# Causal mask from TensorE products to a VectorE pass, with the loop over head pairs written out

## The diff under test

The loop over pairs is written out, with constants for the semaphore values. The dummy steps at its start and end are gone, and with them the fill of `prob16`. The mask is now 1024 columns wide, zero but for the last 128, so that its last `w` columns fit a step of width `w`. On diagonal steps VectorE adds it to the scores in the pass that takes the maxima: the pass writes the negated masked scores back to PSUM and their minimum to `negmax`, and ScalarE's exponential takes them with scale -1. Three weight tiles of the setup now lie in buffers that are used later.

```diff
             def turn(p, k):
 
                 a, w = 2 * steps[k]["at"], 2 * steps[k]["nb"]
-                sp.wait_ge(s["split_lo"], p * STEPS + k + 3)
+                sp.wait_ge(s["split_lo"], p * STEPS + k + 1)
...
-            sp.wait_ge(s["slots_full"], 1)
-            for k in range(-TURN_SEMS, 0):
-                a, w = 2 * steps[k]["at"], 2 * steps[k]["nb"]
-                sp.dma_start_transpose(probT[:, a:a + w, :], split_of(k, 2)).then_inc(s[f"turned{k % TURN_SEMS}"], 16)
...
                 pe.matmul(dst, qh, kh, start=True, stop=False)
-                if st["diagonal"] and half_ + nb == st["nb"]:
-                    d0 = (half_ + nb - 1) * P
-                    pe.matmul(scores[:, k % SCORE_SLOTS, d0:d0 + P], ident16[:, :], mask[:, :], start=False, stop=False)
                 pe.matmul(dst, qh, kl, start=False, stop=False)
                 return pe.matmul(dst, ql, kh, start=False, stop=True)
...
-            with pe.Fori(0, PAIRS // 2) as two:
-                for p in (two * 2, two * 2 + 1):
-                    reader = [("qn_ok", p * UNITS + 2)]
-
-                    for k in range(STEPS):
-                        nk = (k + 2) % STEPS
+            reader = [("qn_ok", 2)]
+            for p in range(PAIRS):
+                for k in range(STEPS):
+                    nk = (k + 2) % STEPS
+                    if p * STEPS + k + 2 < PAIRS * STEPS:
...
                 act.activation(prob[:, k % PROB_SLOTS, 0:w], scores[:, k % SCORE_SLOTS, 0:w], ACT.Exp,
-                               bias=negmax[:, r, part:part + 1]).then_inc(s["exped"], 1)
+                               bias=negmax[:, r, part:part + 1], scale=-1.0 if st["diagonal"] else 1.0).then_inc(s["exped"], 1)
...
-            dve.memset(prob16[:, :], 1.0).then_inc(s["slots_full"], 1)
...
                 dve.wait_ge(s["scored"], n + 1)
-                dve.tensor_reduce(negmax[:, st["unit"] % 2, st["part"]:st["part"] + 1],
-                                  scores[:, k % SCORE_SLOTS, 0:st["nb"] * P], AX.X, ALU.max, negate=True)\
-                    .then_inc(s["maxed"], 1)
+                to = negmax[:, st["unit"] % 2, st["part"]:st["part"] + 1]
+                w = st["nb"] * P
+                of = scores[:, k % SCORE_SLOTS, 0:w]
+                if st["diagonal"]:
+
+                    dve.tensor_tensor_reduce(of, of, mask[:, 1024 - w:1024], op0=ALU.add, op1=ALU.min, scale=-1.0,
+                                             scalar=-MASKED, accum_out=to).then_inc(s["maxed"], 1)
+                else:
+                    dve.tensor_reduce(to, of, AX.X, ALU.max, negate=True).then_inc(s["maxed"], 1)
```

More of the change, by code:

```diff
@@ L98, in build, with sides, finishes @@
     LAST = PAIRS * UNITS - 1
+    def sides(p, k):
+        return [(what, j) for what, j in side[k]
+                if (p < PAIRS - 1 or what != "absorb" and (what not in ("project", "turn_query") or j < UNITS))
+                and (p > 0 or j >= 0)]
+    def finishes(p, k):
+        return [(what, j) for what, j in finish[k] if p > 0 or j >= 0]
     assert STEPS % SCORE_SLOTS == STEPS % PROB_SLOTS == STEPS % TURN_SEMS == 0
     def turned_in(p, k):
-        return 16 * (p * (STEPS // TURN_SEMS) + k // TURN_SEMS + 2)
+        return 16 * (p * (STEPS // TURN_SEMS) + k // TURN_SEMS + 1)
     def split_of(k, part):
@@ L142, in build @@
         ident16 = sb("ident16", [P, P], BF16)
-        mask = sb("mask", [P, P], BF16)
+        mask = sb("mask", [P, 1024], BF16)
         cos_sb = sb("cos_sb", [P, NT, ROPE // 2], F32)
@@ L200, in build @@
         square = raw_out[:, 0, 0:4, 0:C]
+        wkva_f = qn[:, 1, 0, :, :].rearrange("p a c -> p (a c)")
+        wkva_hi = q_hi[:, 1, 0:D].rearrange("p (k c) -> p k c", k=KT)
+        wkva_lo = q_lo[:, 1, 0:D].rearrange("p (k c) -> p k c", k=KT)
         early.close()
@@ L320, in turn @@
                 a, w = 2 * steps[k]["at"], 2 * steps[k]["nb"]
-                sp.wait_ge(s["split_lo"], p * STEPS + k + 3)
-                last = max(steps[k]["users"])
-                if p * STEPS + last >= -LAG:
-                    sp.wait_ge(s["valued"], p * STEPS + last + LAG + 2)
+                sp.wait_ge(s["split_lo"], p * STEPS + k + 1)
+                last = p * STEPS + max(steps[k]["users"])
+                if last >= 0:
+                    sp.wait_ge(s["valued"], last + 1)
                 sp.dma_start_transpose(probT[:, a:a + w, :], split_of(k, 2)).then_inc(s[f"turned{k % TURN_SEMS}"], 16)
@@ L331, in _ @@
                     turn(p, k)
-                    if k < 4:
+                    if k < 4 and p < PAIRS - 1:
                         sp.wait_ge(s["absorbed"], p + 1)
-                        load_key_weights(min(p + 1, PAIRS - 1), k)
-                    elif k < 8:
+                        load_key_weights(p + 1, k)
+                    elif 4 <= k < 8:
                         sp.wait_ge(s["gmapped"], p + 1)
                         load_value_weights(p, k - 4)
[L340 to L343, removed]
+            sp.wait_ge(s["exped"], PAIRS * STEPS)
+            sp.wait_ge(s["maxed"], PAIRS * STEPS)
+            sp.wait_ge(s["q_lo_ok"], PAIRS * UNITS)
+            sp.wait_ge(s["roped"], PAIRS * UNITS)
             sp.wait_ge(s["gmap_ok"], PAIRS)
-            sp.wait_ge(s["w_split"], PAIRS + 1)
+            sp.wait_ge(s["w_split"], PAIRS)
             n = 0
@@ L408, in _ @@
                                    pattern=[[-1, P]], channel_multiplier=1).then_inc(s["ident_ok"], 1)
-            pool.affine_select(out=mask[:, :], in_=mask[:, :], compare_op=ALU.is_ge, fill=MASKED, base=0,
+            tail = mask[:, 1024 - P:1024]
+            pool.affine_select(out=tail, in_=tail, compare_op=ALU.is_ge, fill=MASKED, base=0,
                                pattern=[[-1, P]], channel_multiplier=1).then_inc(s["ident_ok"], 1)
@@ L500, in _ @@
             split_w(1)
-            first_link(None)
+            chained(None)
             split_w_low()
@@ L514, in _ @@
             pool.wait_ge(s["keys_ok"], 8)
-            rope_group(1, 1, 2, first_link)
-            assert count[0] == LEAD
-            with pool.Fori(0, PAIRS // 2) as two:
-                for p in (two * 2, two * 2 + 1):
[L520 to L526, removed]
-                    for k in range(STEPS):
[L529 to L563, removed]
+            rope_group(1, 1, 2, chained)
+            for p in range(PAIRS):
+                for k in range(STEPS):
+                    for what, j in finishes(p, k):
+                        r = j % 2
+                        if what == "least":
+                            pool.wait_ge(s["least_ok"], p * UNITS + j + 1)
+                            pool.tensor_tensor(below[:, r], negall[:, r, :, None].to_broadcast([P, 2, 2]),
+                                               negmax[:, r, 0:4].rearrange("p (a b) -> p a b", b=2),
+                                               ALU.subtract).then_inc(s["below_ok"], 1)
+                        elif what == "weigh":
+                            weigh(r, p * UNITS + j, chained)
+                        elif what == "scale":
+                            scale(r, p * UNITS + j, chained)
+                    for what, i in sides(p, k):
+                        if what == "project":
+                            rope_group(i % 2, i % UNITS, p * UNITS + i + 1, chained)
+                        elif what == "absorb":
+                            split_w(p + 2)
+                            chained(None)
+                            split_w_low()
+                        elif what == "value_map":
+                            pool.wait_ge(s["gmap_sb"], p + 1)
+                            chained(pool.tensor_tensor(gmap_hi[:, p, :], g_f[:, :], one[:, 0:1].to_broadcast([P, D]), ALU.mult))
+                            pool.tensor_tensor(gmap_lo[:, p, :], g_f[:, :], gmap_hi[:, p, :].bitcast(F32),
+                                               ALU.subtract).then_inc(s["gmap_ok"], 1)
@@ L566, in power_of @@
+            weigh(1, LAST, chained)
+            scale(1, LAST, chained)
             def power_of(dst, src, n):
@@ L741, in add_values @@
                 st = steps[k]
-                if k >= 0 and k % 6 == 0:
-                    pe.wait_ge(s["raw_ok"], p * UNITS + st["unit"] + 1)
+                if k % 6 == 0 and p * UNITS + st["unit"] > 0:
+                    pe.wait_ge(s["raw_ok"], p * UNITS + st["unit"])
                 pe.wait_ge(s[f"turned{k % TURN_SEMS}"], turned_in(p, k))
@@ L788, in _ @@
                         if nk % 6 == 0:
                             pe.wait_ge(s["q_lo_ok"], p * UNITS + steps[nk]["unit"] + 1 + UNITS * (k + 2 == STEPS))
-                        pe.wait_ge(s["exped"], p * STEPS + max(k, 1))
+                        if p * STEPS + k > 0:
+                            pe.wait_ge(s["exped"], p * STEPS + k)
                         score(nk)
-                        before = [what for what, j in side[k]] == ["project"]
-                        if not before:
```

(153 more changed lines are left out.)

40 lines of the change are left out of this document (16 added, 24 removed).

## What the kernel has to compute

```python
scores = (jnp.einsum('bshc,btc->bsht', q_lat, kv_cache) + jnp.einsum('bshr,btr->bsht', q_pe, k_pe)) * SCALE
causal = jnp.tril(jnp.ones((S, S), bool))
scores = jnp.where(causal[None, :, None, :], scores, NEG_INF)
attn = jax.nn.softmax(scores, axis=-1)
out_lat = jnp.einsum('bsht,btc->bshc', attn, kv_cache)
```

## Baseline

| | us |
|---|---|
| median of three runs | 1167.48 |
| the profiled execution | 1169.36 |
| its span | 1167.6 |
| TensorE busy (share of the span) | 1046.6 (90%) |
| VectorE busy | 899.2 (77%) |
| ScalarE busy | 791.4 (68%) |
| GpSimd busy | 568.6 (49%) |
| maxima on VectorE, 386 of them | 349.1 |

### Profiler output for the unedited kernel

One profiled execution on the slowest core, in us unless ns is written; L12 is line 12 of the kernel. 1 busy time (PEld: TensorE's weight loads), 2 busy tenths in 40 slices (PEclk: granted clock), 3 DMA queues, 4 the chain that ended last, 5 costly groups with the idle time before them and its releaser, 6 DMA issues.

```text
span 1167.6 us, 30622 instructions
## 1 busy us (share of the span) xinstructions
PE 1046.6 (90%) x11217; PEld 865.9 (74%) x11217; DVE 899.2 (77%) x1418; ACT 791.4 (68%) x1230; POOL 568.6 (49%) x996
## 2 busy tenths in 40 slices
PE   3678998999899989988999899889998997799996
PEld 2566887888678867867787788768876886677875
DVE  6667988788688877867888798778886985676674
ACT  1257887787678877867788788778886884433331
POOL 3443555455345544644464455445653552455532
PEclk9889999999999999999999999999999998999998
DMA  7039999999899989997999999999999997001100
GB/s 175 12 72 171 178 165 152 190 180 161 141 182 180 162 161 168 175 148 146 175 177 161 165 180 180 141 168 178 177 158 162 173 168 169 19 1 36 36 10 28
DMA packets 603816, 162.93 MB, mean 140 GB/s; under 512 B 590096, under 2 KB 603408, under 8 KB 603664
## 3 DMA queue, kind: packets, MB, share of 16 engines
q1 hardware_dynamic: 603664, 160.92, 80.3%
HBM read 13.93 MB, written 2.10 MB: 14 GB/s over the span
## 4 chain that ended last, share of the span: by engine, by line
PE 55%; DVE 16%; DMA 13%; issue 10%; POOL 3%; ACT 2%; SPq 1%; ACTq 0%; POOLq 0%; DVEq 0%
DMA probT<-prob 13%; PE scores L724 8%; PE scores L728 8%; PE scores L729 7%; DVE prob L1303 5%; PE latent L750 4%; DVE negmax L1296 4%; PE latent L752 3%; PE latent L751 3%; PE scores L638 3%; PE shared L638 2%; PE shared L639 2%; PE shared L640 2%; PE scores L639 2%; PE scores L640 2%
## 5 line engine op out<-in xcount | busy, mean ns | idle before, releaser
L1296 DVE TENSOR_REDUCE negmax<-scores 128x1 f32<-128x640 f32 (+7 forms) x386 | 349.1, 905 | 166.4 <-PE scores L729 164.4
L1303 DVE TENSOR_TENSOR prob<-prob 128x640 f16<-128x640 f32 (+7 forms) x384 | 363.1, 946 | 0.0
L1036 ACT ACTIVATE prob<-scores,negmax 128x640 f32<-128x640 f32 (+7 forms) x385 | 331.0, 860 | 7.3 <-DVE negmax L1296 5.8
L985 ACT ACTIVATE prob<-prob 128x640 f16<-128x640 f32 (+7 forms) x384 | 309.2, 805 | 15.8 <-issue 4.2
L724 PE MATMUL scores<-kT_hi,q_hi 128*128 128x512 f32 (+2 forms) x691 | 281.5, 407 | 18.2 <-issue 8.4
L750 PE MATMUL latent<-v_hi,probT 128*128 128x65 f16 x2197 | 247.5, 197 | 45.6 <-DMA probT<-prob 45.3
L750 PEld LDWEIGHTS latent<-v_hi,probT 128*128 128x128 f16 x2197 | 199.7, 97 | 100.4 <-DMA probT<-prob 62.1
L728 PE MATMUL scores<-kT_lo,q_hi 128*128 128x512 f32 (+2 forms) x691 | 270.0, 391 | 0.0
L729 PE MATMUL scores<-kT_hi,q_lo 128*128 128x512 f32 (+2 forms) x691 | 247.5, 358 | 0.0
L751 PE MATMUL latent<-v_lo,probT 128*128 128x64 f16 x2197 | 243.9, 193 | 0.0
L752 PE MATMUL latent<-v_hi,probT 128*128 128x65 f16 x2197 | 242.6, 193 | 0.0
(11 more groups left out here) (193 smaller groups left out, 1887.6 us busy)
## 6 DMA issues: line engine op xcount, KB each, us to landing
probT<-prob SPq DMA_TRANSPOSE x390, 4.3
wqn<-L_attn_wq SPq DMA_DIRECT2D x9, 256.0 KB, 3.5
out_T<-L_attn_x SPq DMA_DIRECT2D x4, 512.0 KB, 4.1
wo_sb<-L_attn_wo SPq DMA_DIRECT2D x16, 128.0 KB, 3.0
x_res<-L_attn_x SPq DMA_DIRECT2D x4, 512.0 KB, 3.5
out<-result SPq DMA_DIRECT2D x8, 256.0 KB, 2.1
wqr<-L_attn_wq SPq DMA_DIRECT2D x18, 64.0 KB, 3.0
w_int<-L_ffn_wq_down SPq DMA_DIRECT2D x2, 352.0 KB, 3.7
```

The costliest lines, as they stand in the source:

```text
L985: return act.activation(dst, src, ACT.Copy, **kw)
L1036: act.activation(prob[:, k % PROB_SLOTS, 0:w], scores[:, k % SCORE_SLOTS, 0:w], ACT.Exp, bias=negmax[:, r, part:part + 1]).then_inc(s["exp ...
L1296: dve.tensor_reduce(negmax[:, st["unit"] % 2, st["part"]:st["part"] + 1], scores[:, k % SCORE_SLOTS, 0:st["nb"] * P], AX.X, ALU.max, negat ...
L1303: dve.tensor_tensor(split_of(k, 1), prob[:, k % PROB_SLOTS, 0:w], split_of(k, 0), ALU.subtract)\
```

## Timing with the edit

Change in run time: -3.7%.

The changed kernel took 1124.72 us (median of four runs, 1122.33 to 1126.53), the kernel before 1168.27 us beside it: a ratio of 0.9627, 95% interval 0.9605 to 0.9648. That is 43.5 us less.

The account below looks back on a forecast made before the run. The prediction took TensorE to bound the pair loop, with little slack behind it. Mask 18 us plus 21 for dummies (6) and writing out (15) made nearly 40, rounded up a little for register waits: 1124 us, range 1088 to 1165.

Parts of the forecast that it names:

- The mask's term: Pair loop, TensorE: 256 mask products of about 0.12 us go, 31 us in all; half to two thirds, 18 us, reaches the end.
- the dummies': Both ends of the pair loop: junk value blocks, score steps, projections, copies and transposes go, estimated at 6 us.
- writing out: Pair loop: three jumps back and all waits computed in registers go, guessed at 15 us.
- the register waits: Pair loop: waits computed in registers, part of the 15 us for writing out; the total was also rounded up a little for them.
- VectorE's pass: Diagonal steps: fused add and minimum, nearly a plain maximum's rate plus perhaps 0.1 us per call, 26 us busy, inside VectorE's idle time.
- TensorE as the bound: Pair loop: TensorE bounds it with little slack behind, busy 106.17 of 115 us, VectorE 93.39, DMA's share full.
- The way to 1200 us: Pair loop: fused pass takes two passes' time, VectorE needs 120 us a pair, kernel ends near 1200 us; slower overall had 0.13.

## Review

### Why the prediction was right in its total and wrong in its terms

The main cause of the 43 us is that the loop's form went, not that the mask moved. Dropping the dummy work took 26.7 us (1154.3 to 1127.6 us, with the mask on TensorE in both) and writing the loop out, alone, 11.2 (from 1165.5, what the kernel before took beside it, to 1154.3). The move of the mask has what is left, 3 to 6 us: with the mask put back on TensorE and all else as changed, the kernel took 1127.6 us, against 1124.7.

- **The time.** 1124 us was forecast and 1124.72 measured, and that is luck. The mask's term was too large by 12 to 15 us, the dummies' too small by 21, and writing out too large by 2 to 4. The terms added up to 39 us, which is 1128; some 4 us more were put on for the register waits, which the 15 us for writing out already held.
- **The mask products on TensorE, 31 us.** Their price per piece, 0.12 us, was read rightly: after the change the score products follow each other with no gap there, and TensorE's busy time is 26.5 us lower than with the mask put back. But the step "I take half to two thirds of the mask's 31 us, 18" failed. The move gave 2.9 us by the medians and 5.7 by the ratios to the kernel before, with intervals that just overlap. The kernel with no mask at all took 1126.0 us and the one with the mask products on TensorE 1127.6, so even taking the mask away entirely was worth 1.6 us, and it was not VectorE's pass that ate the gain. Mask products added to the changed kernel, beside the fused pass, cost 7.6 us, only part of which lies where the products are.
- **TensorE as the bound.** The premise "bounded by TensorE, with little slack behind it" is the error beneath that. TensorE was busy for 92% of the time in the pairs, yet over six pairs, with 21.6 us of its work taken away, its waits grew by 17.9 us, 6.4 for turned probabilities and 11.5 for VectorE and GpSimd, and the pairs took 3.9 us less. The prediction named only transposes as the taker. With only half of each transpose the kernel fell to 1084.9 us, and the same with the mask on TensorE took 1092.1, so even then the move was worth 7 us, and the waits that filled the gap were all for VectorE and GpSimd. That these engines' own chain was nearly as long as TensorE's is the reading of these waits and of the chain that ended last (with half transposes TensorE 38%, VectorE 37%, GpSimd 16%); no run made VectorE or GpSimd faster to test it.
- **The dummy work, forecast 6 us.** Between the written-out kernel with dummies (1154.3 us) and without (1127.6) lie 27 us. The sum had counted TensorE's junk and missed what stood on other engines and in front: a fill of 7.3 us on VectorE ahead of the first layer norm (5.0 us at the start), and the rotation of a query that doesn't exist on GpSimd, for which all that follows the pairs waited 4.3 us, of 7.3 gained at that place. About 7 us lie in the last pair, whose useless projection, absorption and loads are gone; with the loads put back alone the kernel took 1132.4 us, but its last pair was hardly longer than that of another kernel without them (107.1 and 106.6 us), so which of the three it was stays open. The other 6 us, 1 us in each of six pairs that have no dummy steps, stay unexplained: with the one wait put back that the loop had sharper, the six pairs took 660.0 us against 660.5. The places of some buffers, which moved as well, were not tried.
- **Writing out, forecast 15 us.** Nearly right in size: 11 to 13 us with nothing else changed. Nearly all of it lies at the three jumps. The stretches from one pair's copy of its turned output weights to the next pair's that hold a jump took 114.17, 116.70 and 114.26 us, and without the loop 109.82, 111.86 and 112.33, 11.1 us less; three of the other four stretches differ by nothing in sum, and the last is 2.0 us shorter. So the waits computed in registers, the other half of that term, cost at most some 2 us on the path, although "issue" in the chain fell from 10 to 4%.
- **VectorE's pass.** Right in its rate, 688 ns against 681 for 512 elements, and right that it would not hold the kernel up. Its price was too high: 0.1 us per pass had been guessed, 26 us in all. What came was a read of the accumulator, 138 ns in the records; but the next instruction starts with that read, at 255 of 256 passes, and VectorE's busy time is only 6.3 us longer than with the mask on TensorE (895.9 against 889.6). The way to 1200 us, a fused pass of twice the time, did not come.

### What to carry to other kernels

An engine that is busy for more than 90% of a stretch need not set its pace: where several engines pass buffers round, work taken from the busiest one can turn into waits for the next, as 17.9 of 21.6 us did here, and a run without that work, however wrong its output, gives the price before it is moved. Dummy steps that make the turns of a loop alike should be priced by what waits for them at the start and the end, on every engine, and not by their busy time. Around a loop's jump back, look at the timeline for idle time that nothing explains and at the granted clock just behind it.

### What the runs showed of the hardware

- At the loop's three jumps TensorE stood 3.70, 4.71 and 3.31 us, and behind the first it then worked for 3.8 us at a granted clock of 0.55 of full speed, near the lower of its two levels (1.2 and 2.4 GHz). The Trainium skill, "Advanced Engine Details and Errata", section "Control Flow Timing", gives about 108 ns for a compare-and-branch. The trace has no record of the branch itself, but that figure is not the price of a jump here: the engine's gap at the first is over thirty times as long. What fills it the profile doesn't show.
- VectorE's read of the accumulator behind a fused pass, 138 ns in the records, starts together with the next instruction (within 0.04 us at 255 of 256), and hardly adds to the engine's busy time.
- Transposes landed in 4.2 us (median) at 174 GB/s and a DMA share of 1.01, and in 2.9 us when half the bytes were asked for, at 96 GB/s and a share of 0.55. The kernel's time fell by some 40 us with that, many times what the move of the mask products gave.
